# Selective scan and cross attention on one core: GpSimd's two products formed for two states per instruction

### What is the reference?

```python
dA = jnp.exp(dt[..., None] * A)
dBu = dt[..., None] * Bm[:, :, None, :] * xi[..., None]
def step(h, t):
    da, dbu, c = t
    h = da * h + dbu
    return (h, jnp.einsum('bes,bs->be', h, c))
...
y = ys.transpose(1, 0, 2) + xi * Dp
y = y * jax.nn.silu(z)
return jnp.einsum('bse,de->bsd', y, op_w)
```

### Which lines change?

GpSimd's `dbu1_of` and `hc_of` now take two states in one instruction, eight pairs to a step; the drive keeps its ring of four states. The arrays `hs` and `hc` hold six states, with the half as the outer index. GpSimd's order becomes hc of pair p, then the drive of pair p + 2. TensorE sums a pair with four matmuls behind one wait, at other places of its order. The semaphores of both products count pairs. To make room, the weights `wo2` and `wp` lie in the buffer of the convolution's taps and are loaded near the end of the scan.

```diff
+PAIR = 2
+SPAIRS = STATES // PAIR
+OUTS = 6
-        hs = sb("hs", [128, NBUF, HALVES, TOK])
-        hc = sb("hc", [128, NBUF, HALVES, TOK])
+        hs = sb("hs", [128, HALVES, OUTS, TOK])
+        hc = sb("hc", [128, HALVES, OUTS, TOK])
-        wo1, wo2 = (sb(n, [128, PAIRS, DIM]) for n in ("wo1", "wo2"))
-        wp = sb("wp", [DIM, 2 * FF])
+        wo1 = sb("wo1", [128, PAIRS, DIM])
+        wtapf = wtap[:, :, :, :].rearrange("p l a e -> p l (a e)")
+        wo2 = wtapf[:, 0, :].rearrange("p (c d) -> p c d", c=PAIRS)
+        wp = wtapf[:, 1, :]
...
+                if T == STEPS - 2:
+                    sp.wait_ge(S["convp_ready"], HALVES * STEPS)
+                    for dst, src in ((wo2, w_o2), (wp, w_p)):
+                        sp.dma_start(dst, src).then_inc(S["wload"], 16)
...
             def scan0(T, s):
-                wait(V, S["hc_ready"], idx - NBUF + 1)
-                V.tensor_tensor_scan(hs[:, s % NBUF, 0, :], da0[:, s % NBUF, :], d0(s),
+                wait(V, S["hc_ready"], idx // PAIR - OUTS // PAIR + 1)
+                V.tensor_tensor_scan(hs[:, 0, idx % OUTS, :], da0[:, s % NBUF, :], d0(s),
             def scan1(T, s):
-                V.wait_ge(S["dbu1_ready"], idx + 1)
+                V.wait_ge(S["dbu1_ready"], idx // PAIR + 1)
...
+            def dbu1_of(n, p):
+                g = SPAIRS * n + p
...
+                wait(pool, S["scan1_done"], PAIR * g - NBUF + PAIR)
+                pool.tensor_tensor(dbu1[:, ring_of(p), :],
+                                   uu1[:, n % 2, :].rearrange("p (s t) -> p s t", s=1).broadcast_to([128, PAIR, TOK]),
+                                   two_rows(n, p, 1), ALU.mult).then_inc(S["dbu1_ready"], 1)
+
+            def hc_of(T, p):
+                g = SPAIRS * T + p
                 lo = first_col(T)
+                pool.wait_ge(S["scan0_done"], PAIR * g + PAIR)
+                pool.wait_ge(S["scan1_done"], PAIR * g + PAIR)
+                wait(pool, S["y_step"], g - OUTS // PAIR + 1)
+                c_s = two_rows(T, p, 0)[:, :, lo:].rearrange("p (o s) t -> p o s t", o=1)\
+                    .broadcast_to([128, HALVES, PAIR, TOK - lo])
+                pool.tensor_tensor(hc[:, :, slot_of(T, p), lo:], hs[:, :, slot_of(T, p), lo:], c_s, ALU.mult)\
+                    .then_inc(S["hc_ready"], 1)
...
             for T in range(STEPS):
-                for s in range(STATES):
-                    if s + 2 < STATES:
-                        dbu1_of(T, s + 2)
+                for p in range(SPAIRS):
+                    hc_of(T, p)
+                    if p + 2 < SPAIRS:
+                        dbu1_of(T, p + 2)
                     elif live(T + 1):
-                        dbu1_of(T + 1, s + 2 - STATES)
-                    hc_of(T, s)
+                        dbu1_of(T + 1, p + 2 - SPAIRS)
...
-                    if s < 2 and T:
-                        sum_y(T - 1, STATES - 2 + s)
+                    if s in (0, 2) and T:
+                        sum_y(T - 1, SPAIRS - 2 + s // 2)
                     if s == 4:
                         skip(T)
-                    for turn_ in ((), (), (), (), (0,), (1, 2), (3, 4))[s] if s < 7 else (s - 2,):
-                        sum_y(T, turn_)
+                    if s in (5, 6, 8, 10, 12, 14):
+                        sum_y(T, (5, 6, 8, 10, 12, 14).index(s))
```

More of the change, by code:

```diff
@@ L214, in row, with two_rows, slot_of, ring_of @@
             return bc[:, g % RING, which * CHUNK + s % CHUNK, :]
+        def two_rows(n, p, which):
+            g = CHUNKS * n + PAIR * p // CHUNK
+            s = which * CHUNK + PAIR * p % CHUNK
+            return bc[:, g % RING, s:s + PAIR, :]
+        def slot_of(T, p):
+            s = (STATES * T + PAIR * p) % OUTS
+            return slice(s, s + PAIR)
+        def ring_of(p):
+            return slice(PAIR * p % NBUF, PAIR * p % NBUF + PAIR)
         def chunk_wait(eng, n, s):
@@ L892, in spread_rows @@
                 g = CHUNKS * n + c
-                wait(sp, S["hc_ready"], CHUNK * (g - RING + 1))
+                wait(sp, S["hc_ready"], CHUNK // PAIR * (g - RING + 1))
                 src = x_dram[n % 2:n % 2 + 1, 2 * CHUNK * c:2 * CHUNK * (c + 1), :].broadcast_to([128, 2 * CHUNK, TOK])
@@ L900, in _ @@
             W1 = ((wq1[:, :], w_q1), (wk1[:, :], w_k1), (wv1[:, :], w_v1), (wq2[:, :], w_q2), (wk2[:, :], w_k2),
-                  (wv2[:, :], w_v2), (wo1[:, :, :], w_o1), (wo2[:, :, :], w_o2), (wp[:, :], w_p), (wf[:, :, :], w_f),
-                  (bp[:, :], bparams))
+                  (wv2[:, :], w_v2), (wo1[:, :, :], w_o1), (wf[:, :, :], w_f), (bp[:, :], bparams))
             for T in range(-1, STEPS):
@@ L1200, in scan1 @@
                 V.wait_ge(S["da1_ready"], idx + 1)
-                V.wait_ge(S["dbu1_ready"], idx + 1)
-                V.tensor_tensor_scan(hs[:, s % NBUF, 1, :], bank(DA1_BANK), dbu1[:, s % NBUF, :],
+                V.wait_ge(S["dbu1_ready"], idx // PAIR + 1)
+                V.tensor_tensor_scan(hs[:, 1, idx % OUTS, :], bank(DA1_BANK), dbu1[:, s % NBUF, :],
                                      0.0, ALU.mult, ALU.add).then_inc(S["scan1_done"], 1)
@@ L1246, in uu1_of @@
                 V.wait_ge(S["dt_ready"], n + 1)
-                wait(V, S["dbu1_ready"], STATES * (n - 1))
+                wait(V, S["dbu1_ready"], SPAIRS * (n - 1))
                 V.tensor_tensor(uu1[:, n % 2, :], bank(R_STAGE), xi[:, n % 2, 1, :], ALU.mult).then_inc(S["uu1_ready"], 1)
@@ L1256, in gate1 @@
                 lo = first_col(T)
-                V.wait_ge(S["y_step"], STATES * (T + 1))
+                V.wait_ge(S["y_step"], SPAIRS * (T + 1))
                 V.wait_ge(S["zc_ready"], T + 1)
@@ L1350, in _ @@
             taps(1)
[L1352 to L1356, removed]
-                    pool.wait_ge(S["uu1_ready"], n + 1)
[L1358 to L1363, removed]
-                lo = first_col(T)
[L1365 to L1369, removed]
+            def dbu1_of(n, p):
+                g = SPAIRS * n + p
+                if PAIR * p % CHUNK == 0:
+                    chunk_wait(pool, n, PAIR * p)
+                if p == 0:
+                    pool.wait_ge(S["uu1_ready"], n + 1)
+                wait(pool, S["scan1_done"], PAIR * g - NBUF + PAIR)
[4 more added lines that the diff above has]
+                g = SPAIRS * T + p
+                lo = first_col(T)
+                pool.wait_ge(S["scan0_done"], PAIR * g + PAIR)
[5 more added lines that the diff above has]
+                    .then_inc(S["hc_ready"], 1)
             dbu1_of(0, 0)
@@ L1373, in _ @@
             for T in range(STEPS):
-                for s in range(STATES):
-                    if s + 2 < STATES:
-                        dbu1_of(T, s + 2)
+                for p in range(SPAIRS):
+                    hc_of(T, p)
+                    if p + 2 < SPAIRS:
+                        dbu1_of(T, p + 2)
                     elif live(T + 1):
-                        dbu1_of(T + 1, s + 2 - STATES)
-                    hc_of(T, s)
-                    if s == 2 and T % BATCH == 0 and 2 <= T // BATCH + 1 < LAYERS:
+                        dbu1_of(T + 1, p + 2 - SPAIRS)
+                    if p == 1 and T % BATCH == 0 and 2 <= T // BATCH + 1 < LAYERS:
                         taps(T // BATCH + 1)
@@ L1456, in skip, with sum_y @@
                 i.then_inc(S["skip_done"], 1)
-            def sum_y(T, s):
+            def sum_y(T, p):
                 lo = first_col(T)
[L1460 to L1463, removed]
+                pe.wait_ge(S["hc_ready"], SPAIRS * T + p + 1)
+                for k in range(PAIR):
+                    for hf in range(HALVES):
+                        i = mm(bank(Y_BANK + hf, lo), ident[:, :], hc[:, hf, slot_of(T, p).start + k, lo:],
+                               start=False, stop=p == SPAIRS - 1 and k == PAIR - 1)
                 i.then_inc(S["y_step"], 1)
@@ L1521, in _ @@
                         last_step(s)
-            sum_y(STEPS - 1, STATES - 2)
-            sum_y(STEPS - 1, STATES - 1)
+            sum_y(STEPS - 1, SPAIRS - 2)
+            sum_y(STEPS - 1, SPAIRS - 1)
             out_proj_of(STEPS - 1)
```

### Where does the old version spend its time?

One profiled execution on the slowest core, in us unless ns is written; L12 is line 12 of the kernel. 1 busy time (PEld: TensorE's weight loads), 2 busy tenths in 40 slices (PEclk: granted clock), 3 DMA queues, 4 the chain that ended last, 5 costly groups with the idle time before them and its releaser, 6 DMA issues. The chain is left out here.

```text
span 940.2 us, 11599 instructions
## 1 busy us (share of the span) xinstructions
PE 787.2 (84%) x3124; PEld 496.8 (53%) x3124; DVE 769.7 (82%) x1366; ACT 643.7 (68%) x1408; POOL 617.9 (66%) x558
## 2 busy tenths in 40 slices
PE   5588887887979888788788787677899999989978
PEld 2254554544545545355455554355566665558953
DVE  1289999999999999899999999994887776847723
ACT  4587878877878877778887787673666666735423
POOL 2289999999999999999999898995000000014300
PEclk9689999989999999899998899888999999999989
DMA  3558443532525416234254164200000000000000
GB/s 109 225 194 302 158 169 108 210 126 106 200 78 210 169 59 229 91 135 170 92 193 169 63 225 143 83 1 0 1 1 2 0 0 1 1 1 1 1 0 22
DMA packets 16082, 95.14 MB, mean 101 GB/s; under 512 B 3188, under 2 KB 5592, under 8 KB 7832
## 3 DMA queue, kind: packets, MB, share of 16 engines
q1 hardware_dynamic: 16024, 94.48, 28.1%
HBM read 93.30 MB, written 1.18 MB: 100 GB/s over the span
## 5 line engine op out<-in xcount | busy, mean ns | idle before, releaser
L1369 POOL TENSOR_TENSOR hc<-hs,bc 128x640 f32<-128x640 f32 (+1 forms) x256 | 377.1, 1473 | 18.0 <-DVE hs L1202 9.7
L1462 PE MATMUL psum<-hc,ident 128*128 128x320 f32 (+1 forms) x1024 | 323.4, 452 | 68.4 <-POOL hc L1369 67.8
L1462 PEld LDWEIGHTS psum<-hc,ident 128*128 128x128 f32 x1024 | 199.5, 203 | 179.3 <-POOL hc L1369 116.9
L1359 POOL TENSOR_TENSOR drive<-uu,bc 128x320 f32<-128x320 f32 x256 | 221.0, 863 | 23.7 <-DVE uu L1248 23.7
L1202 DVE TENSOR_TENSOR_SCAN hs<-psum,drive 128x320 f32<-128x320 f32 x256 | 208.1, 813 | 24.1 <-ACT psum L949 21.4
L1195 DVE TENSOR_TENSOR_SCAN hs<-drive,psum 128x320 f32<-128x320 f32 x256 | 205.1, 801 | 0.1
L949 ACT ACTIVATE psum<-dt,nega 128x320 f32<-128x320 f32 x256 | 134.0, 523 | 68.2 <-DVE hs L1202 66.3
L958 ACT ACTIVATE drive<-dt,nega 128x320 f32<-128x320 f32 x256 | 138.4, 547 | 0.0
L396 POOL COPY dt<-hs 128x256 f32<-128x256 f32 (+1 forms) x8 | 3.1, 397 | 183.9 <-DVE hc L365 171.4
L1212 DVE TENSOR_TENSOR psum<-psum,bc 128x320 f32<-128x320 f32 x256 | 122.0, 476 | 1.5
L1414 PE MATMUL psum<-hn,wtap 128*128 128x320 f32 x256 | 86.5, 466 | 19.4 <-DVE xi L1226 14.9
(11 more groups left out here) (148 smaller groups left out, 1156.4 us busy)
## 6 DMA issues: line engine op xcount, KB each, us to landing
bc<-x_scratch SPq DMA_DIRECT2D x64, 1280.0 KB, 6.4
wtap<-w_taps SPq DMA_DIRECT2D x4, 512.0 KB, 7.1
win<-w_in SPq DMA_DIRECT2D x4, 256.0 KB, 6.2
wq<-w_q SPq DMA_DIRECT2D x2, 512.0 KB, 8.6
wo<-w_o SPq DMA_DIRECT2D x2, 512.0 KB, 12.7
x_scratch<-xd SPq DMA_DIRECT2D x16, 40.0 KB, 1.5
h<-xT SPq DMA_DIRECT2D x1, 512.0 KB, 4.5
wout<-w_out SPq DMA_DIRECT2D x4, 128.0 KB, 6.2
```

What stands on the lines that cost most here:

```text
L1359: pool.tensor_tensor(dbu1[:, s % NBUF, :], uu1[:, n % 2, :], row(n, s, 1), ALU.mult)\
L1369: pool.tensor_tensor(hc[:, s % NBUF, :, lo:], hs[:, s % NBUF, :, lo:], c_s, ALU.mult).then_inc(S["hc_ready"], 1)
L1462: i = mm(bank(Y_BANK + hf, lo), ident[:, :], hc[:, s % NBUF, hf, lo:], start=False, stop=s == STATES - 1)
```

### How long did it take before?

| What | Value |
|---|---|
| time, median of 3 runs | 943.84 us (943.47 to 946.81) |
| profiled execution, its own time | 942.16 us |
| profiled execution, span | 940.2 us |
| busy PE, DVE, ACT, POOL | 787.2, 769.7, 643.7, 617.9 us |
| mean granted TensorE clock | 0.947 |

### What happened to the run time?

New time over old: 1.0038, so close to no change.

| What | Before | After |
|---|---|---|
| time, median of 20 runs each | 943.65 us (940.64 to 946.91) | 947.18 us (945.43 to 948.68) |
| ratio to before | | 1.0038, 95% interval 1.0027 to 1.0050 |
| profiled execution, own time / span | 942.16 / 940.2 us | 947.25 / 944.8 us |
| busy POOL | 617.9 us | 583.1 us |
| mean granted TensorE clock | 0.947 | 0.940 |

The kernel became slower by 0.38%. GpSimd is busy for 34.8 us less, as intended, and the scan still takes 597.1 us instead of 596.7. Of the 4.6 us between the two profiled executions, 3.5 lie behind the last scan, 0.6 ahead of the first and 0.5 in between.

What follows compares the result with a forecast made beforehand. GpSimd, full at 37.2 us a step, was the bound, VectorE at 35.0 next. A step of about 36.4 saves 0.8 us, 10 us over twelve steps; first drive and last product cost 1 to 2: 935 us, range 923 to 944.

Steps and rivals of the forecast that it cites:

- GpSimd falls to about 34.8 us a step.: GpSimd's products: merging two states saves about 0.15 us twice per pair, 2.4 us a step, from 37.2 us.
- VectorE becomes the limit, and a step can reach about 36.4 us.: Step of the scan: falls from 37.2 us to VectorE's 35.0 plus waits of 0.5 to 1.5, about 36.4.
- GpSimd's lateness reaches VectorE through the order on TensorE.: A sum waits for hc, the convolution stands behind it, ScalarE waits, and the second scan's decay comes late; no size given.
- TensorE's and VectorE's work stays.: While the recurrence runs: merging states lowers only GpSimd's time; VectorE stays at 35.0 us a step.
- The waits that remain come from pair granularity on GpSimd, 0.5 to 1.5 us a step.: Each pair costs GpSimd 4.35 us, hc starts only after both states are scanned: 0.5 to 1.5 us a step.
- The prediction's way to the slower side: VectorE waits 2 us more a step for the drive after late hc; about 952 us, slower given chance 0.11.
- A longer first drive and last product cost 1 to 2 us.: First drive and last product: both take longer in pairs, costing 1 to 2 us.
- The reused buffer costs nothing.: The reused buffer loads long before the attention needs it; no cost in us was given.

### Why was the prediction wrong?

The prediction said 935 us, faster by 9 us, and the kernel went from 943.65 to 947.18 us. The main cause is TensorE's clock at one place of each step. A product of two states reaches TensorE half as often, so TensorE stands idle for 2.5 us before the sum of states 12 and 13, its granted clock falls from 1.00 to 0.50 during that sum, and the sum takes 3.7 to 4.1 us in ten of twelve steps instead of 2.42. The projections of the next step stand behind it, and VectorE waits 1.1 to 1.7 us at state 2. What shows it: with unused matmuls put into this gap and nothing moved, the kernel took 928.05 us (0.9852 of the kernel before on that chip); with the same matmuls at state 9 of the step, away from the gap, it took 946.71 us (1.0017). This waiting ate the gain that was forecast; what then left the kernel slower is the end of the scan, where nothing overlaps a late product.

- *GpSimd falls to about 34.8 us a step.* Right. A pair cost 2908 + 1552 ns, with starts 4.36 us apart where GpSimd did not wait, that is 34.9 us a step. Where the forecast starts from was too low: it took 37.2 us, GpSimd's 16 states, as the step before, and the steps 1 to 12 took 37.8 us on average, since some of them were already held up at state 2 by 1.8 to 3.3 us.
- *VectorE becomes the limit, and a step can reach about 36.4 us.* Right in mechanism, and reached only once the clock was held: 36.0 us in the usual step, and 36.4 on average over steps 1 to 12, with the gap filled. The forecast's own terms, 35.0 us and 0.5 to 1.5 of waits, give 35.5 to 36.5, and it took nearly the upper end without saying why; that 36.4 came out so closely is in part luck. With unused matmuls added to both kernels, the kernel with paired products took 928.05 us (ratio 0.9852) and that with single ones 941.06 us (0.9951), about 1% apart, which is the size of the gain that was forecast. It is not the clean price of pairing, since the mean granted clock between 60 and 534 us was 1.00 in the one and 0.97 in the other.
- *GpSimd's lateness reaches VectorE through the order on TensorE.* Right, and the part of it at state 9 did go: VectorE's waits there fell from 9.9 to 0.9 us.
- *"TensorE's and VectorE's work stays."* This is the step that failed. TensorE's busy time did stay in all (394.4 us between 60 and 534 us before, 389.8 after), and so did its mean clock (0.96 and 0.96). What did not stay is how long the one piece takes that stands ahead of the next step's projections. Pairing gathers TensorE's work into larger pieces with longer gaps: 70.0 us of waiting in 40 pieces of up to 3.8 us instead of 67.8 in 76 of up to 1.8. The lowered clock met the sum ahead of the projections in three steps before the change and in ten after it. The chain through TensorE that the prediction named for the convolution and the decay at state 9 exists at state 2 as well, and there VectorE's wait grew from 11.7 to 19.5 us. Why the clock falls just there in ten steps and not in the other two is not shown.
- *The waits that remain come from pair granularity on GpSimd, 0.5 to 1.5 us a step.* Mostly wrong. Waits for GpSimd's drive were 4.2 us over the whole scan, two of 2.08 us in the steps in which GpSimd also prepares the taps of the convolution. The prediction's way to the slower side, 2 us more of such waits in each step and 952 us, is therefore not what made the kernel slower.
- *A longer first drive and last product cost 1 to 2 us.* Too small. The first scan began 0.6 us later, but with pairs and the gap filled it began 0.6 us earlier than before the change, so the longer first drive is not shown to cost this. And from the last scan to the end it took 3.5 us more. With only the last pair taken singly, the kernel took 944.27 us instead of 947.18 (ratio 1.0017 instead of 1.0038), and the stretch after the last scan was back at 302.3 us. Part of it is the clock again: the last output projection took 1.78 us against 1.13 before the change.
- *The reused buffer costs nothing.* Nothing in the traces speaks against it, though it was not tried alone. With the buffer shared, the kernels with the gap filled or the projections moved were the fastest of all.

So the scan was neither faster nor slower by itself. VectorE's waiting fell by 9.0 us at state 9 and 2.1 at state 6, and rose by 7.8 at state 2 and 3.9 at state 8. The end of the scan makes up 3.5 of the 4.6 us between the two profiled executions.

### What carries over to other kernels?

Merging instructions on one engine changes the rhythm of the engine behind it. The mean clock of that engine hardly shows it: here it was 0.947 before and 0.940 after. Before making pieces larger, look on the consumer for gaps of idle time before each piece, for the granted clock in the window of that piece, and for urgent work that stands behind it in order. If there is such work, issue it ahead, or fill the gap: either turned a loss of 0.4% here into a gain of over 1%. At the end of a pipeline, where nothing overlaps, keep the small pieces: that was worth about 0.2% here.

### What did the runs show of the hardware?

- Added work that nobody uses took a kernel from 947.18 to 928.05 us (ratios 1.0038 and 0.9852), when it stood in a gap before a piece that others waited for. The same work elsewhere in the step left the time at 946.71 us (1.0017).
- The same eight passes took 2.42 us in two steps and 3.65 to 4.11 us in ten others of the same execution, with gaps of 2.51 and 2.40 us ahead of them in the two and 2.40 to 2.87 us in the ten. The pattern of fast and slow steps repeated itself in the run with the added work at state 9, step for step.
- Gaps of about 1 us can precede a lowered clock too: in the kernel before, four passes took 1.34 us after a gap of 0.97 us and 2.47 us after the next gap of 0.97 us.
- GpSimd's products have a fixed part that merging saves: for two states together (2 × 1540 − 2908) = 172 ns for hc and (2 × 864 − 1552) = 176 ns for the drive. VectorE's scans did not change beside it (801 and 813 ns before, 800 and 811 after).
